# Cross-attention and quantised FFN on eight cores: value products from split operands, loaded earlier, with the engines' orders rewritten

## The chip, the cores and the metric

The kernel runs on the 8 NeuronCores of one Trainium2 chip. Each core takes 512 of the 4096 tokens (two batches of 2048) and all the weights; the cores exchange nothing. The metric is the device time of the slowest core in microseconds. Each core has a matrix engine (TensorE, PE in the profile), three engines for elementwise work (VectorE or DVE, ScalarE or ACT, GpSimd or POOL) and a queue for transfers (SyncE or SP). Every engine executes its own list of instructions in order, and they meet at semaphores.

## The reference

```python
# B=2, Sq=2048, 128 context keys, D=512, 16 heads of 32
Q = split_heads(layernorm(x) @ W_Q); K = split_heads(ctx @ W_K); V = split_heads(ctx @ W_V)
scores = einsum('bhqd,bhkd->bhqk', Q, K) / sqrt(32)
attn = softmax(where(mask, -inf, scores))
x = x + (attn @ V merged over heads) @ W_O
# FFN: layernorm(x) and the weight are quantised in blocks of 32 to an FP6 grid
# with a scale each, multiplied, and a bias is added
x = x + dequant(quant(layernorm(x))) @ dequant(quant(weight)).T + bias
```

## The kernel before

The 512 tokens of a core are four tiles of 128, the 512 features four chunks of 128 (four heads each). The order of every engine is written out by hand as a list of calls at the end of its section; nothing is planned at run time. SyncE issues the loads in one order: tokens, context, key weights and query weights in quarters, then the FFN weights, the value weights and the projection weights in one transfer of 1 MB each.

TensorE multiplies in two ways. An f32 matmul appears in the trace as two records. For the query and projection products both operands are split into a rounded high part and a remainder (`_hi`, `_lo`, type float32r), and three products are summed: high x high, high x low, low x high. A copy on ScalarE (`wq_high`, `wo_high`) makes the high part, a subtraction on GpSimd (`wq_low`, `wo_low`) or VectorE (`queries_low`, `keys_low`) the low part.

The stages follow each other so:
1. Front. TensorE multiplies a tile of ones (`keep_warm`), turns the mask into a column and counts earlier valid keys (`valid_before`, VectorE's `first_valid` reads it). VectorE normalises the token tiles (`x_stats`, `x_moments`, `x_variance`, GpSimd's `token_rstd`, `x_norm`), TensorE transposes them (`xT`). `context` turns the context by a matrix `pick` that also replaces masked keys, ScalarE copies it out (`context_turned`, tile `ctxT`), and `keys` multiplies it by the key weights.
2. Queries and maxima. `queries(c, k)` builds chunk c of the queries in four groups of three products. `maxima(c, i)` multiplies the high part of chunk c, token tile i, by block-diagonal keys (`diagonal_keys` on GpSimd), and VectorE's `row_maxima` takes the maximum of each head. Three PSUM banks take turns, so product n waits for maximum n - 3.
3. Attention. `max_rows` transposes the maxima, ScalarE negates them (`negate_max`), `scores(c)` multiplies queries by keys in 32-row tiles and adds the negated maxima, `exps` takes the exponentials into the memory of the query weights (even chunks) or of the value weights (odd chunks). `values(k)` multiplies chunk k of the context by the value weights into one bank, in f32, and `values_out` copies the result; `weigh` multiplies the exponentials by it and `sum_up` sums them. The reciprocals are spread by TensorE (`spread_reciprocals`) and `divide` applies them.
4. Projection and residual: `project(i, k)` for token tile i and chunk k, `residual`, then the second normalisation.
5. FFN: GpSimd divides weights or activations by their block scale (`w_over`, `x_over`), ScalarE rounds to the grid (`round_to_grid`), GpSimd multiplies back (`w_times`, `x_times`), TensorE transposes (`wf_rows`, `xdT_rows`), the result is split (`wf_high`, `wf_low`, `x_high`, `x_low`), and `feed` multiplies. `output` adds the residual and SyncE stores it.

In the rows below the names are those of the tiles: `wq_raw` holds exponentials after stage 2, `wv_raw` too; `k_diag` holds transposed activations in the FFN; `scores` is the memory of PSUM banks 0 to 3.

Of the kernel before, what the change touches and what calls it, by code (L numbers as in the profile page):

```python
# [32 lines left out]
def attention_ffn(nc, x, ctx, mask, w_q, w_k, w_v, w_o, w_f, bias, out):  # L33
# [32 lines left out]
    with ExitStack() as es:  # L66
# [13 lines left out]
        wo_raw = sb("wo_raw", [P, KC, D])  # L80

# [156 lines left out]
        v_full = sem("v_full")  # L238
        v_ready = sem("v_ready")
# [65 lines left out]
        def _(sp):  # L305
# [37 lines left out]
            load_queries(3)  # L343
            load_ffn()
            load_values()
# [9 lines left out]
        def _(pool):  # L355
# [115 lines left out]
            wq_low(1)  # L471
            wq_low(2)
            diagonal_keys(0)
            wq_low(3)
            diagonal_keys(1)
            w_over(0)
            diagonal_keys(2)
            diagonal_keys(3)
            w_times(0)
            wo_low(1)  # L480
            w_over(1)
            wo_low(0)
            w_over(2)
            wo_low(3)
            w_times(1)
            wo_low(2)
            attn_low(0)
            widen_reciprocals(2)
            w_over(3)
            w_times(2)  # L490
            w_times(3)
            x_over(0)
            x_rstd(0)
            x_rescale(0)
            x_times(0)
            x_rstd(1)
            x_over(1)
            x_rescale(1)
            add_bias(0)
            x_times(1)  # L500
            x_rstd(2)
            x_over(2)
            x_rescale(2)
            x_times(2)
            x_over(3)
            x_rstd(3)
# [6 lines left out]
        def _(act):  # L513
# [115 lines left out]
            wq_high(0)  # L629
            xT_high(2)  # L630
            clear_maxima()
            round_identity()
            wq_high(1)
            xT_high(3)
            wq_high(2)
            keys_high()
# [14 lines left out]
            round_to_grid(1)  # L651
            exps(1, 0)
            exps(1, 1)
            negate_max(1)
            weighed_values(0)
            wo_high(2)
            exps(2, 0)
            exps(2, 1)
            wf_high(0)
            weighed_values(1)  # L660
# [3 lines left out]
            round_to_grid(2)  # L664
            attn_high(1)
            weighed_values(3)
            attn_high(2)
            attn_high(3)
            round_to_grid(3)
# [3 lines left out]
            wf_high(1)  # L673
            centre(1)
            round_to_grid(4)
            squares(1)
            x1_variance(1)
            wf_high(2)
            wf_high(3)
            x_high(0)  # L680
            centre(2)
# [13 lines left out]
        def _(dve):  # L695
# [205 lines left out]
            valid_keys()  # L901
            x_stats(0)
            valid_diagonal()
            first_valid()
            x_moments(0)
            pick_matrix()
            x_variance(0)
            x_stats(1)
            same_heads()
            x_norm(0)  # L910
            remainder_rows()
            x_moments(1)
            x_variance(1)
# [4 lines left out]
            mask_column()  # L918
# [3 lines left out]
            x_stats(3)  # L922
            x_moments(3)
# [4 lines left out]
            keys_low()  # L928
            row_picks()
            queries_low(0)  # L930
            row_maxima(0, 0)
            w_amax(0)
            w_scl(0)
            row_maxima(0, 1)
            queries_low(1)
            w_amax(1)
            row_maxima(0, 2)
            w_rscl(0)
            w_scl(1)
            row_maxima(0, 3)  # L940
            row_maxima(1, 0)
            row_maxima(1, 1)
            row_maxima(1, 2)
# [449 lines left out]
```

## Time and profile before

| | us |
|---|---|
| median of 3 runs (lowest, highest) | 79.35 (79.23, 79.58) |
| the profiled execution | 79.34 |
| its span, first to last instruction, slowest core | 77.6 |
| spans of the cores | 76.6 to 77.6 |
| busy: TensorE, VectorE, GpSimd, ScalarE | 72.8, 53.8, 44.3, 42.5 |

A span is measured within the profiled execution, and the difference to its time lies around it. A busy TensorE is not one at its peak: matmuls are pipelined, a record of 0.39 us can be followed by the next after 0.23. In the chain each piece has the time that it holds up the end.

### The profile page before, as it was taken

The numbers are of one execution on the slowest core, as the hardware profiler recorded it, in microseconds if no ns is written. First come the engines' busy times: TensorE is split into PE (matmuls) and PEld (weight loads), VectorE is DVE, ScalarE is ACT, GpSimd is POOL, SyncE is SP. The second block draws the span as 40 slices with busy tenths as digits, with TensorE's granted clock in tenths as the row PEclk, the third lists the DMA queues.
The fourth block names the chain that finished last, engine by engine and source line by source line (L and its number), as shares of the span: only waits on it lengthen the run. The fifth ranks groups of instructions, "written<-read, shape, count | busy, mean of one in ns | idle before, by whom it ended". The sixth has DMA issues, their size and how long they took to land.

```text
span 77.6 us, 1738 instructions; the slowest of 8 cores (76.6 to 77.6 us)
## 1 busy us (share of the span) xinstructions
PE 72.8 (94%) x659; PEld 52.6 (68%) x659; DVE 53.8 (69%) x126; ACT 42.5 (55%) x73; POOL 44.3 (57%) x67
## 2 busy tenths in 40 slices
PE   2999889999999999999999999999999999999960
PEld 0645769999788775536665645677888868777950
DVE  2296985443899988995755869994588897430960
ACT  3400847574110596648988897261978988452000
POOL 6413128639903994198814274007878997889500
PEclk9999999999999999999999999999999999999999
DMA  0999999999989400000000000000000000300244
GB/s 4 212 199 300 253 335 337 361 320 306 272 269 282 76 0 0 0 0 0 8 0 8 0 0 8 0 0 4 0 4 0 8 0 0 135 0 0 100 164 142
DMA packets 4330, 7.97 MB, mean 103 GB/s; under 512 B 354, under 2 KB 610, under 8 KB 4322
## 3 DMA queue, kind: packets, MB, share of 16 engines
q1 hardware_dynamic: 4320, 7.87, 34.0%
q8 instruction: 5, 0.08, 0.4%
q14 instruction: 3, 0.02, 0.1%
q10 hardware_dynamic: 2, 0.00, 0.0%
HBM read 6.82 MB, written 1.05 MB: 101 GB/s over the span
## 4 chain that ended last, share of the span: by engine, by line
PE 82%; DMA 10%; SPq 3%; ACT 1%; issue 1%; DVE 1%
PE scores L1212 15%; PE scores L1100 11%; DMA wq_raw<-in_L_xattn_W_Q 10%; PE scores L1243 7%; PE bank L1243 7%; PE bank L1115 5%; PE bank L1026 5%; PE scores L1145 5%; PE bank L1161 5%; PE bank L1131 4%; PE bank L1086 4%; PE bank L1174 4%; PE bank L1072 4%; SPq L307 2%; PE scores L1174 1%; PE scores L1148 1%
## 5 line engine op out<-in xcount | busy, mean ns | idle before, releaser
L786 DVE TENSOR_REDUCE row_max<-bank 128x4 fp32r<-128x512 f32 x16 | 10.5, 682 | 1.3 <-PE bank L1115 1.2
L408 POOL TENSOR_TENSOR ratio<-wf_raw,rscl 128x512 f32<-128x512 f32 x4 | 4.2, 1050 | 11.7 <-DVE rscl L811 11.7
L560 ACT ACTIVATE grid<-ratio 128x512 fp8e4<-128x512 f32 x8 | 5.0, 630 | 6.2 <-POOL ratio L408 6.2
L383 POOL TENSOR_TENSOR rstd<-veps,mhalf 128x1 f32<-128x1 f32 x8 | 4.4, 556 | 5.3 <-DVE veps L761 5.3
L393 POOL TENSOR_TENSOR wq_lo<-wq_raw,wq_hi 128x512 fp32r<-128x512 f32 x4 | 5.2, 1292 | 3.7 <-ACT wq_hi L515 3.7
L1115 PE MATMUL bank<-k_diag,q 128*128 128x512 f32 x16 | 6.9, 465 | 0.0
L1212 PE MATMUL scores<-wo_hi,xnT_hi 128*128 128x512 f32 x16 | 6.6, 414 | 0.0
L1212 PE MATMUL scores<-wo_lo,xnT_hi 128*128 128x512 f32 x16 | 6.3, 394 | 0.0
L1212 PE MATMUL scores<-wo_hi,xnT_lo 128*128 128x512 f32 x16 | 6.3, 394 | 0.0
L426 POOL TENSOR_TENSOR wo_lo<-wo_raw,wo_hi 128x512 fp32r<-128x512 f32 x4 | 5.1, 1283 | 1.9 <-ACT wo_hi L515 1.8
L1031 PE MATMUL bank<-warm_tile 128*128 128x512 bf16 x9 | 4.2, 626 | 1.5 <-DVE warm_tile L700 1.5
L515 ACT ACTIVATE xnT_hi<-scores 128x512 fp32r<-128x512 f32 x4 | 2.4, 591 | 5.8 <-PE scores L1026 5.8
L583 ACT ACTIVATE wq_raw<-scores,mask_bias 128x1024 f32<-128x1024 f32 x4 | 4.2, 1111 | 1.2 <-PE scores L1148 1.2
L413 POOL TENSOR_TENSOR wv_raw<-grid,dscl 128x512 f32<-128x512 fp8e4 x4 | 4.2, 1051 | 1.1 <-ACT grid L560 1.1
L1100 PE MATMUL scores<-xnT_lo,wq_hi 128*128 128x512 f32 x12 | 4.8, 396 | 0.0
L1100 PE MATMUL scores<-xnT_hi,wq_hi 128*128 128x512 f32 x12 | 4.7, 396 | 0.0
L1100 PE MATMUL scores<-xnT_hi,wq_lo 128*128 128x512 f32 x12 | 4.7, 394 | 0.0
L408 POOL TENSOR_TENSOR ratio<-wq_raw,rscl 128x512 f32<-128x512 f32 x4 | 4.2, 1053 | 0.8 <-DVE rscl L823 0.8
L1072 PE MATMUL bank<-ctxT,wk_raw 128*128 128x128 f32 x32 | 4.2, 280 | 0.4 <-DVE mask_bias L717 0.4
L583 ACT ACTIVATE wv_raw<-scores,mask_bias 128x1024 f32<-128x1024 f32 x4 | 4.2, 1113 | 0.6 <-PE scores L1148 0.6
L1243 PE MATMUL bank<-wf_hi,k_diag 128*128 128x512 f32 x16 | 4.4, 406 | 0.0
L1243 PE MATMUL scores<-wf_hi,k_diag 128*128 128x256 f32 (+1 forms) x24 | 4.4, 323 | 0.0
(145 smaller groups left out, 191.8 us busy)
## 6 DMA issues: line engine op xcount, KB each, us to landing
x<-in_x SPq DMA_DIRECT2D x4, 256.0 KB, 4.9
wk_raw<-in_L_xattn_W_K SPq DMA_DIRECT2D x4, 256.0 KB, 8.2
wq_raw<-in_L_xattn_W_Q SPq DMA_DIRECT2D x4, 256.0 KB, 8.8
wf_raw<-in_L_ffn_weight SPq DMA_DIRECT2D x1, 1024.0 KB, 11.9
wv_raw<-in_L_xattn_W_V SPq DMA_DIRECT2D x1, 1024.0 KB, 15.1
wo_raw<-in_L_xattn_W_O SPq DMA_DIRECT2D x1, 1024.0 KB, 17.0
out_x<-x SPq DMA_DIRECT2D x3, 256.0 KB, 2.1
ctx_sb<-in_ctx SPq DMA_DIRECT2D x1, 256.0 KB, 5.7
```

The costliest lines, as they stand in the source:

```text
L383: nc.gpsimd.tensor_tensor(rstd[at], veps[at], mhalf[:], ALU.pow).then_inc(rstd_ready, 1)
L393: nc.gpsimd.tensor_tensor(wq[1][:, c, :], wq_raw[:, c, :], wq[0][:, c, :].bitcast(F32), ALU.subtract).then_inc(wq_lo[c], 1)
L408: nc.gpsimd.tensor_tensor(blocks(ratio[:, m % 2, :]), blocks(src), per_block(rscl[:, m, :]), ALU.mult).then_inc(ratio_ready, 1)
L426: nc.gpsimd.tensor_tensor(wo[1][:, c, :], wo_raw[:, c, :], wo[0][:, c, :].bitcast(F32), ALU.subtract).then_inc(wo_lo[c], 1)
L560: nc.scalar.activation(grid[:, m % 2, :], ratio[:, m % 2, :], ACT.Copy, bias=-TIE, saturate=False).then_inc(grid_ready, 1)
L583: nc.scalar.activation(probs_by_chunk[c % 2][:, 2 * two:2 * two + 2, :], bank_st[two][:], ACT.Exp, bias=mask_bias[:], scale=SCALE).then_in ...
L786: nc.vector.tensor_reduce(row_max[:, i, c // 2, c % 2:P:DH], bank_mx[n % 3].rearrange("p (h k) -> p h k", k=P), AX_X, ALU.max).then_inc(mx ...
L1072: last = nc.tensor.matmul(bank_kT[:, col(c)], wk_raw[:, k, col(c)], ctxT[:, k, :], start=k + c == 0, stop=k == KC - 1, skip_group_check=True)
L1100: last = nc.tensor.matmul(bank_q[c], wq[a][:, c, col(k)], xnT[b][:, k, :], start=k == 0 and n == 0, stop=k == KC - 1 and n == 2)
L1115: nc.tensor.matmul(bank_mx[n % 3], q2[:, 0, c, col(i)], k_diag[:, c, :, :].rearrange("p h k -> p (h k)"), start=True, stop=True).then_inc( ...
L1212: last = nc.tensor.matmul(bank_wo[i], attnT[a][:, k, col(i)], wo[b][:, k, :], start=k == 0 and n == 0, stop=k == KC - 1 and n == 2)
L1243: last = nc.tensor.matmul(ff[:, columns], xdT[a][i % 2][:, k, :], wf[b][:, k, columns], start=(a, b, k) == (0, 0, 0), stop=(a, k) == (1, K ...
```

## The change

The value products are made of three rounded terms for each chunk, as the queries are: `ctx_parts` and `wv` hold the parts, ScalarE makes the high ones (`context_high`, `wv_high`) and GpSimd the low ones (`context_low`, `wv_low`). The odd exponentials, which overwrite the value weights, wait for the low parts. The value weights are loaded ahead of the FFN weights. One of the seven warm-up products between `valid_before` and `xT(0)` stands behind `context()` now. The hand-written lists of VectorE, ScalarE, GpSimd and TensorE are in a new order in many places.

```diff
@@ SyncE
             load_queries(3)
+            load_values()
             load_ffn()
-            load_values()
             load_projection()
@@ GpSimd
+            def context_low():
+                pool.wait_ge(ctx_hi, 1)
+                nc.gpsimd.tensor_tensor(ctx_parts[1][:], ctxT[:], ctx_parts[0][:].bitcast(F32),
+                                        ALU.subtract).then_inc(ctx_lo, 1)
+
+            def wv_low(k):
+                pool.wait_ge(wv_hi[k], 1)
+                nc.gpsimd.tensor_tensor(wv[1][:, k, :], wv_raw[:, k, :], wv[0][:, k, :].bitcast(F32),
+                                        ALU.subtract).then_inc(wv_lo[k], 1)
@@ ScalarE
+            def context_high():
+                act.wait_ge(ctxT_ready, 1)
+                copy(ctx_parts[0][:], ctxT[:], ctx_hi)
+
+            def wv_high(k):
+                act.wait_ge(wv_in, 16)
+                copy(wv[0][:, k, :], wv_raw[:, k, :], wv_hi[k])
...
+                    if c == 1:
+                        for k in range(KC):
+                            act.wait_ge(wv_lo[k], 1)
@@ ScalarE's list
+            queries_high(0)
+            context_high()
+            wv_high(3)
+            wv_high(1)
+            queries_high(1)
             wq_high(3)
-            queries_high(0)
-            queries_high(1)
-            round_to_grid(0)
+            wv_high(0)
             queries_high(2)
+            round_identity()
             wo_high(3)
-            pick_rows()
+            wv_high(2)
+            queries_high(3)
+            wo_high(2)
+            negate_max(0)
             wo_high(1)
-            queries_high(3)
-            negate_max(0)
             wo_high(0)
@@ VectorE's list, the FFN part
             x1_mean(2)
+            x_amax(2)
             wf_low(2)
+            x_low(0)
             wf_low(3)
-            x_low(0)
-            x_amax(2)
+            x_scl(2)
             residual(3)
@@ TensorE
             def values(k):
                 if k == 0:
-                    pe.wait_ge(wv_in, 16)
+                    pe.wait_ge(ctx_lo, 1)
                     pe.wait_ge(k_lo, 1)
-                last = nc.tensor.matmul(bank_v, ctxT[:, k, :], wv_raw[:, k, :], start=k == 0, stop=k == KC - 1)
+                pe.wait_ge(wv_lo[k], 1)
+                for n, (a, b) in enumerate(((0, 0), (0, 1), (1, 0))):
+                    last = nc.tensor.matmul(bank_v, ctx_parts[a][:, k, :], wv[b][:, k, :],
+                                            start=k == 0 and n == 0, stop=k == KC - 1 and n == 2)
...
             keep_warm(6)
-            keep_warm(1)
             xT(0)
             context()
+            keep_warm(1)
             xT(1)
...
             first_queries(1, 0, 0)
-            queries(1, 0)
             first_queries(1, 1, 0)
             first_queries(1, 0, 1, True)
+            queries(1, 0)
...
+            spread_reciprocals(2)
             project(0, 0)
-            spread_reciprocals(2)
+            project(1, 0)
+            spread_reciprocals(3)
             project(0, 1)
-            spread_reciprocals(3)
-            project(1, 0)
+            project(1, 1)
             wf_rows(1)
-            project(1, 1)
             project(0, 2)
             project(0, 3)
-            project(2, 0)
             project(1, 2)
             project(1, 3)
+            project(2, 0)
             project(2, 1)
-            project(3, 0)
             project(2, 2)
             project(2, 3)
+            project(3, 0)
```

TensorE around the first scores. `scores<-ident_r,row_max` are the turned maxima, `bank<-k_diag,q` the maxima products, `L1131` the value products and the x12 and x4 rows the scores of chunk 0. Before:

```order
L1124 MATMUL scores<-ident_r,row_max 128x128 x4
L1115 MATMUL bank<-k_diag,q 128x512
L1131 MATMUL bank<-wv_raw,ctxT 128x512
L1145 MATMUL scores<-q,k 128x512 x12
L1148 MATMUL scores<-neg_max,pick_max 128x512 x4
L1115 MATMUL bank<-k_diag,q 128x512
L1131 MATMUL bank<-wv_raw,ctxT 128x512
L1115 MATMUL bank<-k_diag,q 128x512
L1131 MATMUL bank<-wv_raw,ctxT 128x512 x2
```

and in the changed kernel, from the first value products on (`L1170`):

```order
L1170 MATMUL bank<-wv_hi,ctx_hi 128x512
L1170 MATMUL bank<-wv_lo,ctx_hi 128x512
L1170 MATMUL bank<-wv_hi,ctx_lo 128x512
L1161 MATMUL scores<-ident_r,row_max 128x128 x4
L1152 MATMUL bank<-k_diag,q 128x512
L1170 MATMUL bank<-wv_hi,ctx_hi 128x512
L1170 MATMUL bank<-wv_lo,ctx_hi 128x512
L1170 MATMUL bank<-wv_hi,ctx_lo 128x512
L1185 MATMUL scores<-q,k 128x512 x12
L1188 MATMUL scores<-neg_max,pick_max 128x512 x4
L1152 MATMUL bank<-k_diag,q 128x512
L1170 MATMUL bank<-wv_hi,ctx_hi 128x512
```

A value chunk is three instructions instead of one. One chunk stands ahead of the turned maxima and one between them and the scores, where it was one between them; one maxima product less stands ahead of the scores.

VectorE at the start, up to the first normalisation. `valid<-bank`, not shown, is ahead of both. Before:

```order
L753 BN_STATS stats<-x 128x6
L714 TENSOR_SCALAR v_diag<-ident,valid 128x128
L727 SCALAR_TENSOR_TENSOR first<-scores,valid 128x1
L757 BN_AGGR mv<-stats 128x2
L734 SCALAR_TENSOR_TENSOR pick<-bank,first,v_diag 128x128
L761 TENSOR_SCALAR veps<-mv 128x1
L753 BN_STATS stats<-x 128x6
L831 CAST same_head<-head_rows 128x128
L766 TENSOR_SCALAR xn<-x,mv,rstd 128x512
```

and in the changed kernel, where the row behind these is the same normalisation, `xn<-x,mv,rstd`:

```order
L764 SCALAR_TENSOR_TENSOR first<-scores,valid 128x1
L790 BN_STATS stats<-x 128x6
L794 BN_AGGR mv<-stats 128x2
L790 BN_STATS stats<-x 128x6
L751 TENSOR_SCALAR v_diag<-ident,valid 128x128
L798 TENSOR_SCALAR veps<-mv 128x1
L794 BN_AGGR mv<-stats 128x2
L771 SCALAR_TENSOR_TENSOR pick<-bank,first,v_diag 128x128
L780 TENSOR_REDUCE low_rows<-ident 128x1
L786 TENSOR_SCALAR neg_low<-low_rows 128x1
L798 TENSOR_SCALAR veps<-mv 128x1
L754 TENSOR_SCALAR mask_bias<-bank 128x1
```

The first valid key is found ahead of the first statistics, and the second statistics and moments, the pick matrix, the remainder rows and the mask bias stand ahead of the first normalisation.

GpSimd, from the second query remainder on (`k_diag` are the diagonal keys, `ratio` and `wf_raw<-grid,scl` belong to the FFN weights). Before:

```order
L393 TENSOR_TENSOR wq_lo<-wq_raw,wq_hi 128x512 x2
L399 TENSOR_TENSOR k_diag<-k,head_rows 128x512
L393 TENSOR_TENSOR wq_lo<-wq_raw,wq_hi 128x512
L399 TENSOR_TENSOR k_diag<-k,head_rows 128x512
L408 TENSOR_TENSOR ratio<-wf_raw,rscl 128x512
L399 TENSOR_TENSOR k_diag<-k,head_rows 128x512 x2
L413 TENSOR_TENSOR wf_raw<-grid,scl 128x512
L426 TENSOR_TENSOR wo_lo<-wo_raw,wo_hi 128x512
```

and in the changed kernel:

```order
L399 TENSOR_TENSOR wq_lo<-wq_raw,wq_hi 128x512
L405 TENSOR_TENSOR k_diag<-k,head_rows 128x512
L399 TENSOR_TENSOR wq_lo<-wq_raw,wq_hi 128x512
L405 TENSOR_TENSOR k_diag<-k,head_rows 128x512
L432 TENSOR_TENSOR ctx_lo<-ctxT,ctx_hi 128x512
L405 TENSOR_TENSOR k_diag<-k,head_rows 128x512
L399 TENSOR_TENSOR wq_lo<-wq_raw,wq_hi 128x512
L437 TENSOR_TENSOR wv_lo<-wv_raw,wv_hi 128x512 x3
L442 TENSOR_TENSOR wo_lo<-wo_raw,wo_hi 128x512
L437 TENSOR_TENSOR wv_lo<-wv_raw,wv_hi 128x512
L405 TENSOR_TENSOR k_diag<-k,head_rows 128x512
L442 TENSOR_TENSOR wo_lo<-wo_raw,wo_hi 128x512
```

Four value remainders and that of the context stand between the diagonal keys; the last query remainder is behind the third diagonal keys, and the first FFN ratio behind all of these rows.

## Rows read from the trace of the kernel before

**Rows 1.** The page: its first line, and busy time of TensorE
```profile
span 77.6 us, 1738 instructions; the slowest of 8 cores (76.6 to 77.6 us)
...
PE 72.8 (94%) x659; PEld 52.6 (68%) x659; DVE 53.8 (69%) x126; ACT 42.5 (55%) x73; POOL 44.3 (57%) x67
```

**Rows 2.** The chain that ended last, core 5: start us, us, what
```profile
28.05 0.70 PE scores L1100 x3
...
29.29 0.30 PE bank L1115
29.59 0.86 PE bank L1131 x2
...
33.09 1.72 PE bank L1131 x4
...
35.05 0.90 PE scores L1145 x11
...
42.13 0.59 PE bank L1026 x4
...
50.12 0.38 PE scores L1188
...
51.20 0.44 PE bank L1026 x4
...
63.89 0.64 PE bank L1026 x4
```

**Rows 3.** Core 2: its span, and its chain up to 17 us
```profile
core 2: 77.6 us, clock 1.000
...
7.22 0.85 PE scores L1026 x4
8.07 1.72 PE bank L1057 x8
...
10.47 1.16 PE bank L1072 x8
```

**Rows 4.** Core 3, the chain up to 17 us
```profile
7.95 0.91 PE bank L1057 x8
```

**Rows 5.** Timeline of core 5: start us, us, engine, line, what, [idle before]
```profile
3.62 0.59 PE L1050 MATMUL scores<-valid,upper 128*128 128x1 f32 x2
...
3.87 0.69 DVE L753 BATCH_NORM_STATS2 stats<-x 128x6 f32<-128x512 f32 x1 [0.61 <-DMA x<-in_x]
...
4.07 3.15 PE L1031 MATMUL bank<-warm_tile 128*128 128x512 bf16 x7
...
6.06 0.55 DVE L766 TENSOR_SCALAR xn<-x,mv,rstd 128x512 f32<-128x512 f32 x1
...
7.01 0.73 PE L1026 MATMUL scores<-ident,xn 128*128 128x128 f32 x4
...
7.99 0.73 SPq L319 DMA_DIRECT2D wf_raw<-in_L_ffn_weight  x1
...
9.50 1.13 PE L1072 MATMUL bank<-ctxT,wk_raw 128*128 128x128 f32 x8 [0.37 <-DVE mask_bias L717]
...
11.57 0.72 PE L1086 MATMUL bank<-xnT_hi,wq_hi 128*128 128x256 f32 x4 [0.32 <-ACT wq_hi L515]
...
16.32 0.72 PE L1086 MATMUL bank<-xnT_hi,wq_hi 128*128 128x256 f32 x4
```

**Rows 6.** The page's DMA issues: KB each, us to landing
```profile
wf_raw<-in_L_ffn_weight SPq DMA_DIRECT2D x1, 1024.0 KB, 11.9
wv_raw<-in_L_xattn_W_V SPq DMA_DIRECT2D x1, 1024.0 KB, 15.1
```

**Rows 7.** The page's groups: GpSimd remainders of the query weights
```profile
L393 POOL TENSOR_TENSOR wq_lo<-wq_raw,wq_hi 128x512 fp32r<-128x512 f32 x4 | 5.2, 1292 | 3.7 <-ACT wq_hi L515 3.7
```

**Rows 8.** Timeline of ScalarE: exponentials of chunk 0
```profile
31.63 2.12 ACT L583 ACTIVATE wq_raw<-scores,mask_bias 128x1024 f32<-128x1024 f32 x2 [1.19 <-PE scores L1148]
```

**Rows 9.** DMA issues of core 0, the FFN weights
```profile
wf_raw<-in_L_ffn_weight SPq DMA_DIRECT2D x1, 1024.0 KB, 12.9
```

More of the change, by code:

```diff
@@ L80, in attention_ffn @@
         wo_raw = sb("wo_raw", [P, KC, D])
+        wv = [sb(f"wv_{s}", [P, KC, D], F32R) for s in ("hi", "lo")]
+        ctx_parts = [sb(f"ctx_{s}", [P, KC, P], F32R) for s in ("hi", "lo")]
         ident = sb("ident", [P, P])
@@ L238, in attention_ffn @@
         v_full = sem("v_full")
+        ctx_hi = sem("ctx_hi")
+        ctx_lo = sem("ctx_lo")
+        wv_hi = [sem(f"wv_hi{k}") for k in range(KC)]
+        wv_lo = [sem(f"wv_lo{k}") for k in range(KC)]
         v_ready = sem("v_ready")
@@ L471, in _ @@
             wq_low(1)
+            diagonal_keys(0)
             wq_low(2)
-            diagonal_keys(0)
+            diagonal_keys(1)
+            context_low()
+            diagonal_keys(2)
             wq_low(3)
-            diagonal_keys(1)
+            wv_low(3)
+            wv_low(1)
+            wv_low(0)
+            wo_low(3)
+            wv_low(2)
+            diagonal_keys(3)
+            wo_low(1)
             w_over(0)
-            diagonal_keys(2)
-            diagonal_keys(3)
+            wo_low(2)
+            w_over(1)
             w_times(0)
-            wo_low(1)
-            w_over(1)
             wo_low(0)
             w_over(2)
-            wo_low(3)
-            w_times(1)
-            wo_low(2)
             attn_low(0)
             widen_reciprocals(2)
+            w_times(1)
             w_over(3)
@@ L668, in _ @@
             attn_high(3)
+            round_to_grid(2)
+            wf_high(1)
             round_to_grid(3)
@@ L901, in _ @@
             valid_keys()
+            first_valid()
             x_stats(0)
+            x_moments(0)
+            x_stats(1)
             valid_diagonal()
-            first_valid()
-            x_moments(0)
+            x_variance(0)
+            x_moments(1)
             pick_matrix()
-            x_variance(0)
-            x_stats(1)
-            same_heads()
+            remainder_rows()
+            negate_rows()
+            x_variance(1)
+            mask_column()
             x_norm(0)
-            remainder_rows()
-            x_moments(1)
-            x_variance(1)
+            row_picks()
             x_norm(1)
@@ L922, in _ @@
             x_stats(3)
+            slot_rows()
             x_moments(3)
@@ L949, in _ @@
             row_maxima(2, 1)
+            w_rscl(0)
             row_maxima(2, 2)
-            w_amax(2)
-            row_maxima(2, 3)
-            w_rscl(1)
-            w_scl(2)
-            row_maxima(3, 0)
-            row_maxima(3, 1)
-            w_amax(3)
-            w_scl(3)
-            w_rscl(2)
-            row_maxima(3, 2)
+            w_amax(1)
+            row_maxima(2, 3)
+            w_scl(1)
+            row_maxima(3, 0)
+            w_rscl(1)
+            row_maxima(3, 1)
+            row_maxima(3, 2)
+            w_amax(2)
             row_maxima(3, 3)
             reciprocals(0)
+            w_scl(2)
+            same_heads()
             rec_high(0)
+            w_amax(3)
             rec_remainder(0)
-            slot_rows()
             widen_reciprocals(0)
@@ L987, in _ @@
             w_rscl(3)
+            wf_low(1)
             residual(0)
             x1_mean(0)
+            residual(1)
+            x1_mean(1)
             x_amax(0)
@@ L992, in _ @@
             x_rscl(0)
-            residual(1)
-            x1_mean(1)
-            wf_low(1)
             x_amax(1)
@@ L1266, in _ @@
             first_queries(1, 0, 0)
-            queries(1, 0)
             first_queries(1, 1, 0)
             first_queries(1, 0, 1, True)
+            queries(1, 0)
             queries(1, 1)
+            maxima(0, 0)
             queries(1, 2)
-            maxima(0, 0)
+            maxima(0, 1)
+            queries(2, 0)
             queries(1, 3)
-            maxima(0, 1)
             maxima(0, 2)
-            queries(2, 0)
+            queries(2, 1)
             maxima(0, 3)
-            queries(2, 1)
             queries(2, 2)
             maxima(1, 0)
+            queries(2, 3)
+            maxima(1, 1)
             queries(3, 0)
             queries(3, 1)
-            maxima(1, 1)
             maxima(1, 2)
-            queries(2, 3)
+            queries(3, 2)
             maxima(1, 3)
-            queries(3, 2)
+            queries(3, 3)
             maxima(2, 0)
             maxima(2, 1)
-            queries(3, 3)
+            values(0)
+            max_rows(0)
             maxima(2, 2)
-            max_rows(0)
+            values(1)
+            scores(0)
             maxima(2, 3)
-            values(0)
-            scores(0)
+            values(2)
             maxima(3, 0)
-            values(1)
             maxima(3, 1)
-            values(2)
             values(3)
```

59 lines of the change are left out of this document (26 added, 33 removed).

## Prediction

> **What bounds the kernel now.** I began with the busy shares and the spans of the cores. TensorE is busy 94% of the span, and the cores end between 76.6 and 77.6 us [rows 1]. The program around the profiled span costs 79.34 - 77.6 = 1.7 us, which the change leaves alone, and 79.34 is the median of the runs (79.35), so the sum is made against 79.34. One per cent is 0.79 us; less than 0.5%, 0.40 us, is what a measurement of this kernel cannot tell from no change.
>
> Then the chain that ended last, on core 5. From the first query products on it is TensorE almost without a break: they wait 0.32 us for the rounding of the first query weights on ScalarE [rows 5], and from 11.57 us on every piece but the last output is a matmul, as in [rows 2]. So a microsecond of TensorE work that is taken out there is a microsecond of the end, as long as ScalarE, GpSimd and VectorE deliver as early as TensorE then asks. The reader is to look in these rows for two things: what one value product costs, and which pieces are longer than others of their form.
>
> Third, the first 12 us on other cores. Core 2 spans 77.6 us as core 5 does [rows 3], but for another reason: its eight context records took 1.72 us in the chain, those of core 3 0.91 [rows 3, 4]. The same instructions ran at half the rate on core 2. The granted clock of its row is 1.000, so I go by the rates: they are those of the lower of TensorE's two levels (1.2 against 2.4 GHz). The keys began at 10.47 there. The warm-up products ran at the lower level on core 5 too: seven of them from 4.07 to 7.01 are 0.42 us each [rows 5], while 128x512 products later go at 0.70 / 3 = 0.23 us [rows 2].
>
> **The value products.** Before, four f32 matmuls of 128x512, two records each: one and one of 0.86 us and the last two in 1.72, 3.44 us in all on the chain [rows 2]. After, three rounded terms for each of four chunks, of the form of the query terms: 12 x 0.70 / 3 = 2.80 us. That is -0.64 us. Behind the turned maxima one maxima product took 0.30 us where its form takes 0.23, just ahead of an f32 product [rows 2]; without f32 weights to load I take that 0.07 us back too. **-0.70 us** on a chain that has nothing beside it; I give the bounds -0.64 and -0.75.
>
> **What feeds them.** ScalarE gets five more copies of about 0.5 us and GpSimd five more subtractions at 1.29 us [rows 7], 6.5 us of work on the engine whose results TensorE asks for. They are free only if the queues keep time, so I followed the queues. Values are now issued where FFN weights were: that transfer landed 11.9 us after its issue, the second one 15.1 [rows 5, 6], so values are there at about 7.99 + 11.9 = 19.9 and FFN weights, issued 0.8 later, at about 23.9. In ScalarE's queue the wait for the values stands ahead of the copy of query chunk 1. That chunk is complete near 22.0: from 16.32 on [rows 5] come three half groups of chunk 0 (0.5 each), five groups of queries (0.70 each), two maxima products (0.23 each) and 0.2 until the last result is out; two value copies from 19.9 end at about 21.0. Margin 1 us. Behind that copy stands the rounding of query weights 3, ready near 23.1, then GpSimd's remainder until 24.4; TensorE reaches query chunk 3 at 16.32 + 1.5 + 8 x 0.70 + 6 x 0.23 = 24.8. Margin 0.3 us. Next on GpSimd come value remainders 3, 1 and 0, the last at about 28.2; the first value product is due four groups and four maxima later, at 28.5. Margin 0.3 us. Remainder 2 ends at 30.7 and the last diagonal keys at 31.7, due at 32.0 and 32.7. The first FFN ratio waits behind all of them until about 33, but the FFN transposition, which began at 42.13 [rows 2], asks for it only after 41.
>
> The turned maxima now have 0.23 + 0.70 = 0.93 us of cover for ScalarE's negation (0.6 us), where they had 0.30 + 0.86. The scores of chunk 0 then start 0.24 us later than before, as two value products stand ahead of them (+0.54) and one maxima product less (-0.30); the exponentials, which ended at 31.63 + 2.12 = 33.75 [rows 8], end near 34.0, and TensorE wants scores of chunk 1 at 34.35. Margin 0.35 us. So I cost the feeding at nothing; with its cover gone the price is what the remainder is late by, 0.3 to 1.1 us.
>
> **The front.** VectorE now waits for the count of earlier valid keys (ready at 3.62 + 0.59 = 4.2) ahead of the first statistics, which began at 3.87, and has the second statistics, four short moment and mask instructions and the pick matrix ahead of the first normalisation. Adding up their pitches, that normalisation moves from 6.06 to about 6.9 and ends at 7.45 [rows 5]. TensorE, with one warm-up product less, is done near 6.65 and waits until about 7.5 for the first transposition, which began at 7.01: 0.5 us late. On core 5 the keys began at 9.50 after 0.37 us of waiting for the mask bias [rows 5], which is now early; the context turn and its copy reach them at about 9.9, and the first queries, which waited 0.3 us for weights, at 11.65: 0.1 us late. On a late-clock core there is no such slack: on core 2 the keys began at 10.47, right behind the copy of the context [rows 3]. But there the context work may meet the faster clock on its way. I take +0.25 us for the core that ends last, bounds +0.1 (as core 5) and +0.5 (all of the shift).
>
> **The warm-up.** The product moved behind the context fills a wait that TensorE has there anyway (0.23 us at the higher level, 0.42 at the lower), beside ScalarE's copy of 0.61 us. What speaks against the move is the 0.85 us of standing still it leaves at 6.65. In the rows of before TensorE had run without a break from 4.07 when the rate rose, near 7 us on core 5, before 8 on core 3 and past 9.7 on core 2, so nothing shows that it rises as early after a break. The Trainium skill ("TensorE: Matmul & The Clock Gate", Part 1) says that the slow clock is the default and that activity releases it; by that rule the break could cost more than its own length. The rows agree so far that all cores start at the lower rate. I leave the rule out of the sum and make its case a rival.
>
> **The later orders.** The projection now finishes token tile 1 and 2 earlier (tile 1 by 0.7 us, tile 2 by 1.6 in TensorE's order), and the last spread of reciprocals stands one product later. Before, that spread took 0.38 us where its form takes 0.23, and the transposition of the second activation tile 0.64 where a transposition between others takes 0.44, and the first FFN one 0.59 [rows 2]; the third activation tile lost as much. These are waits for VectorE and GpSimd, 0.5 us together. Against that the last FFN low part is moved behind the first activation low part, due at 62.2 and ready at 61.9, and VectorE's second amax now stands behind the second residual, which takes back half of tile 0's lead. I take half of the waits back: **-0.25 us**, bounds 0 and -0.5.
>
> Sum for the core that ends last: -0.70 + 0.25 - 0.25 = -0.70 us. **79.34 - 0.70 = 78.64, I say 78.65 us.** With bounds of the same terms: -0.75 + 0.1 - 0.5 = -1.15 (78.2) and -0.64 + 0.5 + 0 = -0.14 (79.2).
>
> **Rivals.**
> The clock rises later (slower, 17%). One core comes out of the break at the lower level and stays there until the keys' first chunk is done. Priced by rows of core 2 [rows 3]: a transposition group costs 0.85 instead of 0.44 us, eight records 1.72 instead of 0.91, the warm-up product 0.2 more: +0.4 + 0.8 + 0.2 = 1.4 us, so 78.65 + 1.4 = 80.05. If it lasts through the first queries too, another 1.4 us: 81.45. It decides from 1.1 us on. For it: core 2 was at that edge already, and the slowest core sets the time. Against it: it rose in mid-run without any change in what TensorE did, and TensorE's work from 7.5 on is as dense as before.
>
> The feeding is late (no change, 20%). Three margins of 0.3 us stand in a row, each worked out from pitches of one profile. If the values land after 20.9 (core 0, where the first big transfer took 12.9 us [rows 9], is at that edge), query chunk 1's copy is late, then the remainder of query weights 3, and TensorE stops at chunk 3 or at the first value product for 0.3 to 0.7 us: 79.0 to 79.35. Against it: TensorE's work ahead of chunk 3 holds no other wait.
>
> All later waits go and the front is free (10%): -0.70 + 0.1 - 0.5, 78.2 us. Against it: a lead in one tile mostly exposes the next engine.
>
> A value term costs more than a query term, so the change doesn't do what it says: the same form, engine and types, below 3%, inside the second rival.
>
> **How the numbers follow.** My forecast has 53%, with its own range 78.2 to 79.2; the rivals 17, 20 and 10. Faster by over 0.5% (below 78.95): 0.47 of the 53, all of the last rival, little of the others: 0.58. Within 0.5%: 0.05 of the forecast and most of the second rival: 0.23. Slower by over 0.5%: nearly all of the clock case, and the late end of the feeding: 0.19. The range of 78.1 to 79.9 leaves out most of the clock case and a little below.
>
> **What the profile of the changed kernel would show.** Twelve value records of 0.23 us in the chain, none of 0.43; scores of chunk 1 starting near 34.4 on core 5; the first transposition at about 7.5 and the keys at about 9.9, on a late-clock core near 10.7; no TensorE idle at query chunk 3 and at the first value product. Wrong would be: context or keys at 0.21 us a record on the last core beyond 10 us, a stop at 24.8 or 28.5, or the end of TensorE's stream less than 0.4 us earlier though the value products shrank as said.

## The result and the profile after

| | before | changed |
|---|---|---|
| median, us (lowest, highest; runs) | 79.47 (79.23, 79.58; 4) | 81.21 (80.93, 82.19; 4) |
| the profiled execution, us | 79.34 | 81.21 |
| spans of the cores, us | 76.6 to 77.6 | 76.8 to 79.5 |

The ratio is 1.0211, 95% interval 1.0170 to 1.0253: the change made the kernel 1.7 us slower. For reading the experiments: times are medians of all executions of a kernel and ratios those of its fast ones alone, and on the chip of e1 to e4, which granted TensorE 0.96 to 0.99 of its clock on every core throughout, the kernel before took 81.59 us, so those four stand against that number alone.

The page of the changed kernel, where [rows 1] had 72.8 us of TensorE, and two of its cores:

```profile
span 79.5 us, 1758 instructions; the slowest of 8 cores (76.8 to 79.5 us)
...
PE 73.5 (93%) x663; PEld 55.3 (70%) x663; DVE 55.3 (70%) x126; ACT 45.3 (57%) x78; POOL 51.1 (64%) x72
```

```profile
core 1: 79.5 us, clock 1.000
core 2: 76.9 us, clock 1.000
```

TensorE is busy longer, with less to multiply, and cores that run the same program differ by 2.6 us. The timelines of TensorE on these two cores say where (columns as in [rows 5]). Core 1:

```profile
4.07 2.72 PE L1068 MATMUL bank<-warm_tile 128*128 128x512 bf16 x6
7.42 1.11 PE L1063 MATMUL scores<-ident,xn 128*128 128x128 f32 x4 [0.63 <-DVE xn L803]
8.33 1.91 PE L1094 MATMUL bank<-pick,ctx_sb 128*128 128x128 f32 x8
...
11.32 1.58 PE L1109 MATMUL bank<-ctxT,wk_raw 128*128 128x128 f32 x8
...
13.09 0.36 PE L1123 MATMUL bank<-xnT_hi,wq_hi 128*128 128x256 f32 x1
```

Core 2:

```profile
4.11 2.72 PE L1068 MATMUL bank<-warm_tile 128*128 128x512 bf16 x6
7.46 0.66 PE L1063 MATMUL scores<-ident,xn 128*128 128x128 f32 x4 [0.63 <-DVE xn L803]
7.95 1.06 PE L1094 MATMUL bank<-pick,ctx_sb 128*128 128x128 f32 x8
...
9.70 1.16 PE L1109 MATMUL bank<-ctxT,wk_raw 128*128 128x128 f32 x8
11.05 0.36 PE L1123 MATMUL bank<-xnT_hi,wq_hi 128*128 128x256 f32 x1
```

Both stop for 0.63 us until VectorE's first normalisation is out, and both start the first transposition within 0.04 us of each other. On core 1 it takes 1.11 us, the eight context records 1.91, and the first queries start at 13.09; on core 2 it is 0.66, 1.06 and 11.05. Six of the eight cores go as core 1 does (first queries at 12.80 to 13.21), core 6 as core 2 does. Before, first queries started at 10.88 to 11.85. The granted clock of the rows is 1.000 here too, so the level is read off the rates: core 1 stays at the lower one (1.2 GHz) until some way into its keys.

The chain of core 1 from the first value products on, which answers to [rows 2]:

```profile
29.98 0.71 PE bank L1170 x3
30.68 0.30 PE scores L1161 x4
30.98 0.31 PE bank L1152
31.29 0.69 PE bank L1170 x3
...
33.59 0.69 DVE row_max L823
34.28 1.04 DVE scl L835
...
37.35 1.10 PE bank L1214 x64
...
49.90 0.97 issue
50.88 0.69 DVE rec_wide L892
51.57 0.04 issue
51.61 0.50 PE scores L1228
...
65.73 0.44 PE bank L1063 x4
...
68.98 0.44 PE bank L1063 x4
```

A value chunk is 0.7 us where it was 0.86. The later transpositions of activations wait no more (0.44 each, where [rows 2] had 0.64 for one). But the chain now leaves TensorE ahead of the last spread of reciprocals (`spread_reciprocals(3)`, L1228). TensorE stands still there on all eight cores, by the timeline for 0.6 us, and the 0.97 us of "issue" is no idle engine: VectorE was in the middle of an instruction. VectorE and GpSimd in that stretch, core 1:

```profile
49.41 1.54 DVE L734 TENSOR_TENSOR xnT_lo<-xn,xnT_hi 128x512 fp32r<-128x512 f32 x1
50.88 0.68 DVE L892 TENSOR_TENSOR rec_wide<-rec_rows,slot_mask 128x512 fp32r<-128x512 f32 x1
```

```profile
49.28 1.13 POOL L419 TENSOR_TENSOR wf_raw<-grid,scl 128x512 f32<-128x512 fp8e4 x1 [0.92 <-ACT grid L589]
```

Before, on core 5:

```profile
48.34 0.68 DVE L697 TENSOR_TENSOR xnT_lo<-xn,xnT_hi 128x512 fp32r<-128x512 f32 x1
```

`attn_low(1)` took 1.54 us on all eight cores where the same subtraction took 0.68 or 0.69 on every core before, and on core 1 it ends 0.54 us after GpSimd's `w_times(1)` ends at 50.41. Read together, it waited for GpSimd's instruction and then ran; e7 puts that to the test. The same thing happens once more on core 1, in the maxima:

```profile
34.20 1.12 DVE L835 TENSOR_SCALAR scl<-amax 128x16 f32<-128x16 f32 x1
```

```profile
34.23 1.05 POOL L414 TENSOR_TENSOR ratio<-wf_raw,rscl 128x512 f32<-128x512 f32 x1
```

On the other seven cores that small instruction took 0.16 to 0.20 us.

One sum over the stages holds the cores apart. From the start of the first queries to the end of TensorE's last product, core 2 took 74.96 - 11.82 = 63.14 us before and 74.20 - 11.05 = 63.15 after; across the cores it was 63.1 to 63.2 before (63.4 on core 5) and 63.0 to 63.15 after (63.3 on core 1). So all behind the first queries came out even, and the loss lies ahead of them.

### The profile page after: what moved, and what is told of

The parts are those of the page before. It is cut to its first block, busy times and chain, and to the rows that moved or that the text cites. A ratio compares the mean times of both kernels' runs of the same rounds, so it can differ in the third digit from the quotient of the medians.

```text
span 79.5 us, 1758 instructions; the slowest of 8 cores (76.8 to 79.5 us)
## 1 busy us (share of the span) xinstructions
PE 73.5 (93%) x663; PEld 55.3 (70%) x663; DVE 55.3 (70%) x126; ACT 45.3 (57%) x78; POOL 51.1 (64%) x72
## 3 DMA queue, kind: packets, MB, share of 16 engines
HBM read 6.82 MB, written 1.05 MB: 99 GB/s over the span
## 4 chain that ended last, share of the span: by engine, by line
PE 82%; DVE 10%; issue 2%; ACT 1%; DVEq 0%
PE scores L1252 12%; PE scores L1137 11%; PE scores L1283 7%; PE bank L1283 7%; PE bank L1109 5%; PE bank L1063 5%; PE bank L1201 5%; PE bank L1214 4%; PE bank L1152 4%; PE scores L1063 4%; PE bank L1123 4%; PE scores L1185 3%; DVE row_max L823 3%; PE bank L1094 2%; PE bank L1068 2%
## 5 line engine op out<-in xcount | busy, mean ns | idle before, releaser
L823 DVE TENSOR_REDUCE row_max<-bank 128x4 fp32r<-128x512 f32 x16 | 10.5, 675 | 1.0 <-PE bank L1152 1.0
L419 POOL TENSOR_TENSOR wf_raw<-grid,scl 128x512 f32<-128x512 fp8e4 x4 | 4.8, 1203 | 3.6 <-ACT grid L589 3.6
L1152 PE MATMUL bank<-k_diag,q 128*128 128x512 f32 x16 | 6.3, 412 | 0.0
L405 POOL TENSOR_TENSOR k_diag<-k,head_rows 128x512 fp32r<-128x512 f32 x4 | 4.2, 1043 | 2.3 <-ACT k L536 2.3
L437 POOL TENSOR_TENSOR wv_lo<-wv_raw,wv_hi 128x512 fp32r<-128x512 f32 x4 | 5.1, 1292 | 0.0
L734 DVE TENSOR_TENSOR xnT_lo<-scores,xnT_hi 128x512 fp32r<-128x512 f32 x4 | 2.7, 687 | 3.0 <-ACT xnT_hi L536 3.0
```

What stands on the lines that cost most here:

```text
L419: nc.gpsimd.tensor_tensor(blocks(dequantised(m)), blocks(grid[:, m % 2, :]), per_block(scl[:, m, :] if m < TILES else dscl[:, m - TILES, : ...
L437: nc.gpsimd.tensor_tensor(wv[1][:, k, :], wv_raw[:, k, :], wv[0][:, k, :].bitcast(F32), ALU.subtract).then_inc(wv_lo[k], 1)
L823: nc.vector.tensor_reduce(row_max[:, i, c // 2, c % 2:P:DH], bank_mx[n % 3].rearrange("p (h k) -> p h k", k=P), AX_X, ALU.max).then_inc(mx ...
L1152: nc.tensor.matmul(bank_mx[n % 3], q2[:, 0, c, col(i)], k_diag[:, c, :, :].rearrange("p h k -> p (h k)"), start=True, stop=True).then_inc( ...
```

## Experiments

The times that follow are medians; "first queries" is the span of their starts over the eight cores in the profiled execution.

**e1, e2, e3, e4: the front, first attempt.** e1 is the changed kernel with both edits of the front taken back; e2 takes back the warm-up product alone, e3 VectorE's order alone, and e4 leaves both and adds two warm-up products ahead of the first transposition. The edits on TensorE's list are these, e2 and then e4:

```diff
             keep_warm(6)
+            keep_warm(1)
             xT(0)
             context()
-            keep_warm(1)
```

```diff
             keep_warm(6)
+            keep_warm(2)
             xT(0)
             context()
             keep_warm(1)
```

and of e3 on VectorE's:

```diff
-            first_valid()
             x_stats(0)
-            x_moments(0)
-            x_stats(1)
             valid_diagonal()
-            x_variance(0)
-            x_moments(1)
+            first_valid()
+            x_moments(0)
             pick_matrix()
+            x_variance(0)
+            x_stats(1)
+            x_norm(0)
             remainder_rows()
+            x_moments(1)
+            x_variance(1)
             negate_rows()
-            x_variance(1)
             mask_column()
-            x_norm(0)
```

> The changed kernel with the whole front of the kernel before: all seven warm-up products ahead of the first transposition, and VectorE's first normalisation in its early place. Theory of the clock (the stop of TensorE after the warm-up keeps its clock at the lower level on most cores): the first query products are back at 11.1 to 12.1 us on all cores, and the time is near 79.4 us, as the value products give 0.64 us and the late spread of reciprocals takes 0.6. Rival, the feeding (the longer queues of ScalarE and GpSimd are what costs): the time stays near 81 us.

> The changed kernel with the seventh warm-up product back ahead of the first transposition; the normalisation stays late. TensorE then stops for 0.2 to 0.4 us instead of 0.65. Theory of the clock: fewer cores begin the keys at half rate, 79.4 to 80.5 us. Rival, plain lateness (the first transposition starts 0.4 us late and pushes the rest, at whatever clock): only the product's own 0.2 to 0.4 us behind the context come back, 80.8 to 81.0 us.

> The changed kernel with the first normalisation back in its early place; the seventh warm-up product stays behind the context. TensorE doesn't stop ahead of the first transposition, but it has run one product less when it gets there. Theory of the clock, if the stop is what counts: as with the whole front, near 79.4 us. If the amount of work ahead counts: still late on several cores, 80 to 81 us. Rival, plain lateness: 79.4 us too, since the transposition is early.

> The changed kernel with two more warm-up products ahead of the first transposition, which fill the stop: the transposition is as late as in the changed kernel or 0.1 us later. Theory of the clock: the cores rise as in the kernel before, the first queries start at 11.5 to 12.3 us, 79.4 us. Rival, plain lateness: nothing comes back, 81.2 us or more. This run tells the two apart.

Measured: 81.77, 81.83, 81.49 and 81.46 us beside 81.59 for the kernel before. The last core's first queries started at 12.07, 12.50, 11.67 and 12.52, and the first keys took 1.06 to 1.16 us on all cores of all four, the higher level. None came near the 79.4 us that had been said, since this chip takes 81.59 for the kernel before; against that number the four are 0.2 us above (e1, e2) and 0.1 below (e3, e4). That fits the theory that the stop costs, but the changed kernel itself had not run on this chip, and the times of the four lie too close to tell them apart. So all were run again, the changed kernel first.

**e5: the changed kernel, unedited.**

> The changed kernel once more, as the control of the next three and of the runs before, which had a chip of its own state. Theory of the clock: several cores run their context records and the keys' first ones at half rate and start the first queries near 13.1 us; 2% over the kernel before. Rival (the slow clock there was chance): the first queries start at 11.3 to 12.5 on all cores, and the ratio is near 1.00, as in the four runs before.

81.23 us, ratio 1.0230 (1.0206 to 1.0254). Seven cores had first queries at 12.64 to 13.45, core 2 at 11.01. The loss repeats. In its other executions it is other cores that end early (core 4 alone at 76.7 us in one of them), so the core that escapes need not be the same.

**e6: both edits of the front taken back** (e1's kernel).

> The changed kernel with the whole front of the kernel before, again, beside the changed one. Theory of the clock: 1.3 to 1.8 us below the changed kernel, and within 0.3 us of the kernel before, since the value products (-0.64) and the late spread of reciprocals (+0.6) cancel. Rival: as the changed kernel, less at most 0.5.

79.54 us, ratio 1.0013 (0.9988 to 1.0038): the whole loss is gone with the front, but no gain appears. First queries at 10.47 to 11.81. Core 3 still has VectorE's long instruction and the spread behind it, in its timeline and its chain:

```profile
48.13 1.54 DVE L734 TENSOR_TENSOR xnT_lo<-xn,xnT_hi 128x512 fp32r<-128x512 f32 x1
```

```profile
48.62 0.97 issue
49.59 0.69 DVE rec_wide L892
50.29 0.04 issue
50.33 0.50 PE scores L1228
```

**e7: e6 with the FFN product of GpSimd out of that place.** `round_to_grid(1)` on ScalarE stands right behind the first weighed values, and `w_times(1)` on GpSimd right behind `wo_low(0)`:

```diff
@@ GpSimd's list
             wo_low(0)
+            w_times(1)
...
-            w_times(1)
@@ ScalarE's list
+            round_to_grid(1)
...
-            round_to_grid(1)
```

> The front of the kernel before, and FFN weight tile 1 rounded and multiplied back earlier (ScalarE right behind the first weighed values, GpSimd ahead of the third ratio), so that GpSimd doesn't run it beside VectorE's remainder of attention chunk 1. Theory of the collision (VectorE's subtraction took 1.54 instead of 0.69 us while GpSimd worked, so the last reciprocals were late): that subtraction takes 0.69 us again, TensorE's wait at the last spread falls from 0.8 to under 0.2 us, 0.6 us below the run with the front alone. Rival (what is late is ScalarE's high part, ready at 48.68): the subtraction ends no earlier and the time stays.

79.08 us, ratio 0.9944 (0.9916 to 0.9973), the only version that beats the kernel before. First queries at 10.83 to 11.85, as in e6. The subtraction takes 0.68 or 0.69 us on all eight cores again, and the chain stays on TensorE. VectorE of core 1, and the chain of core 2:

```profile
48.17 0.68 DVE L734 TENSOR_TENSOR xnT_lo<-xn,xnT_hi 128x512 fp32r<-128x512 f32 x1
48.78 0.68 DVE L892 TENSOR_TENSOR rec_wide<-rec_rows,slot_mask 128x512 fp32r<-128x512 f32 x1
```

```profile
47.95 0.43 PE bank L1228
48.39 1.40 PE scores L1252 x6
49.79 0.29 PE scores L1228
```

From first queries to TensorE's end six cores take 62.3 to 62.4 us, where four of e6 took 63.0 to 63.1. The other two of e7, cores 1 and 2, took 62.6; they end last, and on them the `scl` of the maxima takes 1.13 and 1.15 us. That is 0.5 us less than before, about what the ratio says (0.45 us).

**e8: e6 with the value products back in f32**, all copies and subtractions that feed the three terms kept:

```diff
-                for n, (a, b) in enumerate(((0, 0), (0, 1), (1, 0))):
-                    last = nc.tensor.matmul(bank_v, ctx_parts[a][:, k, :], wv[b][:, k, :],
-                                            start=k == 0 and n == 0, stop=k == KC - 1 and n == 2)
+                last = nc.tensor.matmul(bank_v, ctxT[:, k, :], wv_raw[:, k, :], start=k == 0, stop=k == KC - 1)
```

> The front of the kernel before, and the value products in f32 from the unsplit context and weights; the splitting on ScalarE and GpSimd and all waits for it stay. If the three rounded terms give what the rows said: 0.64 to 0.70 us above the run with the front alone. If their gain is lost behind other engines: no difference.

80.70 us, ratio 1.0149 (1.0111 to 1.0188). Its chain on core 6 has each value chunk as before:

```profile
28.71 0.86 PE bank L1169 x2
29.57 0.29 PE scores L1161 x4
```

First queries to TensorE's end is 63.7 to 63.8, so 0.7 us above the undisturbed cores of e6. By the ratios the two kernels differ by 1.1 us. The other 0.4 isn't in TensorE's stream behind the first queries, which start no later than in e6 (10.83 to 11.81), and the two profiled executions, 80.14 and 79.57 us, don't show it; it stays open.

**e9: the kernel before with the two edits of the front alone.** VectorE's list has the changed order up to the first normalisation (`same_heads` keeps its place ahead of it, as before), and TensorE's:

```diff
             keep_warm(6)
-            keep_warm(1)
             xT(0)
             context()
+            keep_warm(1)
```

> The kernel before, with only the two front edits of the change: VectorE's list up to the first normalisations in the changed order, and six warm-up products ahead of the first transposition with the seventh behind the context products. Values stay f32, transfers and all later orders stay as before. Theory (TensorE's late start after the stop sets the loss): first queries start at 12.6 to 13.5 on most cores, the value part gives nothing back, so the time is that of before plus about 1.7 us, 81.0 to 81.4, the same as the whole change or a little above. Rival (the loss needs the new loads or the later orders of ScalarE and GpSimd too): first queries by 12.0 and less than 0.6 us above before.

81.07 us, ratio 1.0194 (1.0162 to 1.0226): the front alone makes the whole loss. Seven cores have first queries at 12.82 to 13.55, core 3 at 11.01. The chain of core 7:

```profile
7.42 1.11 PE scores L1026 x4
8.54 1.71 PE bank L1057 x8
10.24 0.43 PE bank L1031
10.67 0.85 PE scores L1026 x4
11.52 1.71 PE bank L1072 x8
```

Here even the first keys are wholly at the lower level, 1.71 us for eight records where [rows 3] has 1.16.

**e10, e11: one of the two edits taken back** (e2's and e3's kernels).

> The changed kernel with the seventh warm-up product back ahead of the first transposition; VectorE's late normalisation stays. If the length of TensorE's stop is what keeps it at the lower rate, the stop shrinks from 0.63 to about 0.2 us, most cores have the faster rate by the keys, and the time is near 79.6 to 80.0. If the lateness of the normalisation is the cost, the time stays at 80.8 to 81.2.

> The changed kernel with VectorE's early normalisation back and the seventh warm-up product left behind the context products. The stop ahead of the first transposition goes down to about 0.3 us and everything behind it is 0.4 us earlier. If either edit alone opens the loss only together with the other, the time is near 79.5 to 79.8. If the missing seventh product is the cost by itself, it stays at 80.8 to 81.2.

79.87 us, ratio 1.0040 (1.0017 to 1.0062), and 79.90 us, ratio 1.0011 (0.9979 to 1.0043). In e10 the stop is 0.20 to 0.41 us, and in e11, whose six products are followed at once by an early transposition (6.58 to 6.76), there is none. First queries start at 11.01 to 12.24 and at 10.50 to 11.65. (One of e10's twelve executions took 81.13 us, with two cores at 79.1 and 79.4; it was not profiled, so what held them is not shown.) Either edit without the other costs 0.3 us or less; the two together make the stop of 0.63 us, and that costs.

The execution of e11 that was profiled is one of the long ones, 80.66 us, and its length does not come from the front. Core 0, which ended last, took 64.62 us from first queries to TensorE's end, where core 3 took 63.05:

```profile
32.72 2.41 DVE L835 TENSOR_SCALAR scl<-amax 128x16 f32<-128x16 f32 x1
```

```profile
32.78 1.07 POOL L414 TENSOR_TENSOR ratio<-wf_raw,rscl 128x512 f32<-128x512 f32 x1
33.79 1.31 POOL L442 TENSOR_TENSOR wo_lo<-wo_raw,wo_hi 128x512 fp32r<-128x512 f32 x1
```

It is the small instruction that took 1.12 us on core 1 of the changed kernel, and here it ends only with the second of two GpSimd instructions (35.13 and 35.10 us). Three maxima stand behind it on VectorE, and TensorE waits for them. Core 4 of the same execution shows another cost of the new order of loads: the FFN weights, now second, landed at 24.02 us, VectorE waited 1.24 us for them ahead of its maxima, and the first value product came 0.7 us later against the first queries than on core 3. That core did not end last.

**e12: late, but without a stop** (e4's kernel).

> The changed kernel with two more warm-up products ahead of the first transposition (eight there), VectorE's late normalisation and the product behind the context left as they are. TensorE then starts the transposition as late as in the changed kernel or later, at 7.4 to 8.2, but without a stop ahead of it. If the stop is what costs: the context, keys and first transpositions are at the faster rate on most cores, first queries start by 12.3, and the time is 79.8 to 80.4, below the changed kernel's 81.2 though the start is no earlier. If lateness is what costs: 81.2 or more.

79.84 us, ratio 1.0031 (0.9997 to 1.0066). This is the run that separates lateness from standing still. Its core 1:

```profile
4.07 3.30 PE L1068 MATMUL bank<-warm_tile 128*128 128x512 bf16 x8
7.42 0.66 PE L1063 MATMUL scores<-ident,xn 128*128 128x128 f32 x4
7.91 1.06 PE L1094 MATMUL bank<-pick,ctx_sb 128*128 128x128 f32 x8
...
9.66 1.16 PE L1109 MATMUL bank<-ctxT,wk_raw 128*128 128x128 f32 x8
```

The transposition starts at 7.42, as on core 1 of the changed kernel; VectorE is as late, and TensorE has two products more to do. The first queries start at 11.01 instead of 13.09. On five cores the first transposition still runs at the lower level (1.05 to 1.11 us), but by the second all eight are at the higher, and first queries start by 12.37. Core 7, whose transposition starts latest (7.68), is past the lower level when the product behind the context runs, which takes 0.22 us in the chain and not 0.43.

## Why the prediction was wrong

**The step that failed is the warm-up.** The prediction had the mechanism, the place and nearly the sizes: it foresaw the stop (0.85 us; it was 0.63), said that a core could come out of it at the lower level, and priced that at 80.05 us, or 81.45 if it lasted through the first queries. But it left it out of the sum and gave it 17%. What decided it wrongly was the argument that TensorE's work from 7.5 on is as dense as before. The second transposition tells the level: its timeline row is 0.60 us at the higher and 1.06 at the lower. In the changed kernel, e5 and e9 together, 24 cores had a stop of 0.63 to 0.91 us. On 20 of them that row is 0.88 to 1.06, at 10.46 or later, and the keys begin at 11.18 or later; the other four were fast from the first transposition on. In e6, e7, e10, e11 and e12, with stops of 0.41 us or none, it is 0.60 to 0.85 on all 40 cores, and the keys begin at 9.05 to 11.02. In e12 the work behind that place was the same, instruction for instruction, as in the changed kernel (in e6, e7 and e10 the one product behind the context is missing). The rows of before had been read for how late the rate rises with no break, and nothing in them bore on a break; that called for an even chance at least. And since the slowest of eight cores sets the time, a good chance for one core is nearly a certainty for the kernel: with 4 of 24 escaping, a run in which all eight escape is hardly to be expected.

The Trainium skill ("TensorE: Matmul & The Clock Gate", Part 1) has the slow clock as the default that activity releases. The trace agrees: on core 1 the same instructions from the same start, 7.42 us, are fast behind unbroken work (e12, a second transposition of 0.60 us) and slow behind a break (1.06). The prediction quoted that rule as a rival and should have given it the sum.

**The front** without the clock was sized well. Its +0.25 us stands beside e10 and e12, whose normalisation is as late but whose stop is short or none: by their ratios they are 0.3 and 0.25 us above the kernel before, and e6, with the front taken back, 0.1, so the lateness alone is worth about 0.2 us. The normalisation ended at 7.4 (7.45 was said).

**The values** did what was said. Core 2 took 34.98 - 11.82 = 23.16 us from the first queries to the scores of chunk 1 before and 33.57 - 11.05 = 22.52 after, -0.64, the smaller of its bounds. The 0.07 us behind the turned maxima did not come back: that product still takes 0.30 to 0.31 us. e8 against e6 shows 0.7 us by reversal.

**The feeding** is hidden in the changed kernel, as costed, and as tightly. GpSimd's remainder of query weights 3 ended at 23.86 on core 2 and the three value remainders at 27.61, where TensorE began the first value product at 27.79: a margin of 0.2 us; it is 0.3 on the other seven cores, as was said.

```profile
23.80 3.81 POOL L437 TENSOR_TENSOR wv_lo<-wv_raw,wv_hi 128x512 fp32r<-128x512 f32 x3
```

What was late on some cores was another thing: VectorE's `scl` beside GpSimd's first FFN ratio. The prediction had moved that ratio to about 33 us and asked only when the FFN wants it, not what VectorE does then. It costs 0.3 us between first queries and the projection where it strikes (core 1 of the changed kernel; 0, 3 and 6 of e6; 1 and 2 of e7), and 1.6 on core 0 of e11.

**The later orders** were put at -0.25 us and came out at 63.0 - 63.1 + 0.64, about +0.55. Of the waits that were to go, two did: the transpositions of 0.64 and 0.59 us in the chain became 0.44. The first FFN transposition kept its 0.59, and the three transpositions in a row behind the projection (two of FFN weights, one of activations) take 1.52 us where they took 1.31. Without the new wait, in e7, the stretch from first queries to TensorE's end is 0.8 us shorter than before, of which 0.64 is the values and 0.15 the orders, inside the bounds of 0 and -0.5. The +0.7 between that and the changed kernel is the new wait. The step had looked at which result stands behind which on each engine's list, and not at which instructions of VectorE and GpSimd would now run at the same time. The Trainium skill ("SBUF — State Buffer", section "Who interferes with whom") says that a VectorE instruction with two inputs in SBUF, and some with one, contend with GpSimd for a pair of ports, and that the one which comes first holds them for its whole instruction while the other is blocked. The trace agrees: GpSimd's instruction started 0.13 us ahead, VectorE's took 1.54 us instead of 0.68 and ended 0.54 after it, and it took 0.68 in e7, where that instruction of GpSimd is moved.

Adding up, term by term: values -0.64, the front's lateness +0.2, the orders +0.55, and the clock, by the ratios of e5 against e10 and e12, +1.5 to +1.6. That is +1.6 to +1.7 us, and the result was +1.7. The two profiles say the same by cores. Core 1, the last one after, started its first queries 13.09 - 11.57 = 1.52 us later than core 5, the last one before, and took 63.32 instead of 63.38 us from there to TensorE's end. The rest of the 1.9 us between their spans lies behind TensorE's last product, where core 1 took 79.5 - 76.4 = 3.1 us and core 5 before 2.6; the other cores took 2.65 to 3.0 after. What sets that was not tried.

## What to carry to other kernels

While TensorE is still at its lower clock, a stop can cost more than its length (here 0.63 us cost 1.5), and the slowest core shows it: fill the wait with dummy products until the real operand is there, and count a product that is taken from the warm-up together with any delay of what it waited for. When a list is put in a new order, lay VectorE's and GpSimd's instructions over one another in time, not only against their own inputs: an elementwise instruction on one can hold the other up for nearly its whole length, and the chain shows that as "issue" or as a longer row, not as a wait. A gain on the critical engine is only seen once the stop and the collisions are gone: values and orders were worth 0.4 us in e7 (79.08 against 79.50), where one of the two collisions is gone, and nothing as they were written.

## What the runs showed of the hardware

- Behind a stop of 0.63 to 0.91 us from 6.8 us on, TensorE was at its lower level until past 10.5 us on 20 of 24 cores; behind stops of 0.20 to 0.41 us ahead of the same transposition (e10) it was so on none of 8. The four that escaped were at the higher level right behind the stop; none changed level in between.
- The granted clock read 1.000 throughout on cores that ran at half rate until 11 to 13 us; only the duration of equal instructions (0.85 against 0.44 us for a transposition) shows the level.
- A VectorE subtraction on 128x512 f32 took 1.54 instead of 0.68 us beside a GpSimd multiplication of 1.13 us that had started 0.13 earlier, and a VectorE instruction on only 128x16 elements 1.12 instead of 0.17 us, and 2.41 us beside two GpSimd instructions in a row. GpSimd's subtractions of 1.25 to 1.29 us beside VectorE's maxima, which read PSUM, did neither engine harm (0.70 us at most for a maximum).
